# Two-layer perceiver block on 8 cores: the first gate product moves ahead of the row sums, small loads are packed, one ScalarE copy moves

### Which function is being tuned?

```python
def _L0_xattn_ref(x1, x2, x1_scale, x1_zp, x2_scale, x2_zp):
    q1 = fake_quant(x1, x1_scale, x1_zp)      # clip(round(x / s + z), 0, 255), then (q - z) * s
    q2 = fake_quant(x2, x2_scale, x2_zp)
    return jnp.matmul(q1, q2)

def _dequant(qweight, scales, qzeros, g_idx):  # 4-bit codes, 8 in an int32
    ...
    return (w.astype(scales.dtype) - z[g_idx].astype(scales.dtype)) * s

# last layer
h = jax.nn.silu(xf @ Wg) * (xf @ Wu)           # Wg, Wu: 1024 x 2752
out = h @ Wd                                   # Wd: 2752 x 1024

# the whole
x = x + _L0_xattn_ref(_layernorm(x), ctx, ...)   # ctx: 4 x 1024 x 1024
x = x + _L0_attn_ref(_layernorm(x), ...)
x = x + _L0_ffn_ref(_layernorm(x), ...)          # router, sign weights
x = x + _L1_xattn_ref(_layernorm(x), ctx, ...)
x = x + _L1_attn_ref(_layernorm(x), ...)
x = x + _L1_ffn_ref(_layernorm(x), ...)
```

### What does the change do?

It has three parts.

1. Small loads: `x`, `ident`, `swap` and the four quantisation parameters become one tensor of 772 columns and one load. Eleven later small loads become three: seven tensors in `later`, three in `l0`, and `scales0` by itself. The host lays the tensors side by side.
2. ScalarE: the copy of the transposed rows (`turn_scalar(0)`) stands ahead of the fourth activation of the context codes instead of behind it.
3. TensorE at the start of the gate stage: the product of unit 1 (it takes units 0 and 1) stands ahead of the scales of unit 17 and of the row sums; the scales of unit 18 stand between them. For steps 0 to 2 GpSimd's scales run one unit ahead and not three.

```diff
-SMALL = 16 * 11
+SMALL = 16 * 3
+FIRST_PARTS, FIRST_COLS = columns([HALF, P, P, 4])
+LATER_PARTS, LATER_COLS = columns([2 * PACK + ND, S, S, 32, 4, 96, 4])
+L0_PARTS, L0_COLS = columns([2 * HD0, HALF, KT * 8])
...
-            sp.dma_start(x[:], a["x"]).then_inc(x_in, 16)
-            for dst, src in ((ident[:], "ident"), (swap[:], "swap"), (par, "small")):
-                sp.dma_start(dst, a[src]).then_inc(const_in, 16)
+            sp.dma_start(first[:], a["first"]).then_inc(first_in, 16)
             for g in range(2, FIRST["q0"]):
                 load(g)
-            for dst, src in ((mask[:], "mask"), (rope.rearrange("p a c -> p (a c)"), "rope"), (blockmask, "blockmask"),
-                             (bias, "bias"), (scales0[0:8], "scales0"), (gate0.rearrange("p k e -> p (k e)"), "gate0"),
-                             (own[:], "own"), (iota[:], "iota"), (gT[:], "g_rows"), (spread_of[:], "spread_of"),
-                             (level, "level")):
+            for dst, src in ((later[:], "later"), (l0, "l0"), (scales0[0:8], "scales0")):
                 sp.dma_start(dst, a[src]).then_inc(small_in, 16)
...
-            def expand_below(limit):
+            def expand_below(limit, ahead=POOL_AHEAD):
 
-                while vec_next[0] < min(limit, NI) or pool_next[0] < min(limit + POOL_AHEAD, NI - 3):
+                while vec_next[0] < min(limit, NI) or pool_next[0] < min(limit + ahead, NI - 3):
                     if vec_next[0] in POOL_NO:
                         vec_next[0] += 1
-                    elif pool_next[0] < min(limit, vec_next[0]) + POOL_AHEAD and pool_next[0] < NI - 3:
+                    elif pool_next[0] < min(limit, vec_next[0]) + ahead and pool_next[0] < NI - 3:
                         expand(pool_next[0])
                         pool_next[0] += 3
                     else:
                         expand(vec_next[0])
                         vec_next[0] += 1
 
+            def gate_up(t):
+
+                j, m, q = UNIT_ITEMS[t]
+                if q == 1:
+                    made(M, t - 1)
+                made(M, t)
+                for c in range(4):
+                    w = w_four(t)[:, c % 2, c // 2] if q == 2 else w_pair(t - 1 + c // 2)[:, c % 2]
+                    ins = M.matmul(gu_bank(m, q - 1)[tile(c), 0:w.shape[1]], xT[:, j, 0:SOWN], w, start=(j == 0),
+                                   stop=(j == PACK - 1), skip_group_check=True)
+                ins.then_inc(gu_used, 3 - q)
...
-            for i in range(NW - 2, NW):
-                expand(i)
+            expand(NW - 2)
             M.wait_ge(xj_act, 1)
             M.wait_ge(xj_dve, 1)
+            gate_up(1)
+            expand(NW - 1)
+            expand_below(NW, 1)
             M.wait_ge(rows_set, 1)
...
-                expand_below(min(NP + EARLY, max(NW + 2 + 3 * t // 4, t + LEAD)))
-                j, m, q = UNIT_ITEMS[t]
-                if q == 0:
+                expand_below(min(NP + EARLY, max(NW + 2 + 3 * t // 4, t + LEAD)), POOL_AHEAD if t > 2 else 1)
+                _, m, q = UNIT_ITEMS[t]
+                if q == 0 or t == 1:
                     continue
...
-            for c in range(4):
+            for c in range(3):
                 code_relu(c)
             turn_scalar(0)
+            code_relu(3)
             split_hi("ctxT", 1)
...
-            V.wait_ge(x_in, 16)
+            V.wait_ge(first_in, 16)
             ln_stats(0)
-            V.wait_ge(const_in, 48)
+            V.wait_ge(first_in, 16)
```

More of the change, by code:

```diff
@@ L96, in used, with columns @@
     return USE_NO[FIRST[name] + count - 1]
+def columns(widths):
+    return [(sum(widths[:i]), w) for i, w in enumerate(widths)], sum(widths)
+FIRST_PARTS, FIRST_COLS = columns([HALF, P, P, 4])
+LATER_PARTS, LATER_COLS = columns([2 * PACK + ND, S, S, 32, 4, 96, 4])
+L0_PARTS, L0_COLS = columns([2 * HD0, HALF, KT * 8])
 class Chain:
@@ L125, in build @@
         V, A, M, G = nc.vector, nc.scalar, nc.tensor, nc.gpsimd
-        x = sb("x", [P, HALF], F32)
+        first = sb("first", [P, FIRST_COLS], F32)
+        x, ident, swap, par = (first[:, c:c + n] for c, n in FIRST_PARTS)
+        later = sb("later", [P, LATER_COLS], I32)
+        gT, mask, own, iota, blockmask, spread_of, level = (later[:, c:c + n] for c, n in LATER_PARTS)
+        mask, own, iota, blockmask, spread_of, level = (t.bitcast(F32) for t in (mask, own, iota, blockmask, spread_of, level))
         ln = sb("ln", [P, HALF], F32)
@@ L132, in build @@
         xTh, xTl = xT_split[:, 0], xT_split[:, 1]
-        ident = sb("ident", [P, P], F32)
         identh = sb("ident_bf16", [P, P], BF16)
-        swap = sb("swap", [P, P], F32)
-        own = sb("own", [P, S], F32)
-        mask = sb("mask", [P, S], F32)
         st = sb("st", [P, 192], F32)
@@ L176, in build @@
         split_hi_done, split_lo_done, w_used = sems("split_hi_done split_lo_done w_used")
-        const_in, small_in, x_in, pads_set = sems("const_in small_in x_in pads_set")
+        first_in, small_in, pads_set = sems("first_in small_in pads_set")
         dve_step, = sems("dve_step")
@@ L261, in xT_of @@
             return xT[:, k, :]
-        par = column(4)
         rcp1, rcp2, ss = column(1), column(1), column(1)
@@ L366, in build @@
         vblk = c1(KV0 * 64, F32).rearrange("p (j c) -> p j c", j=KV0)
-        rope = c1(2 * HD0, F32).rearrange("p (a c) -> p a c", a=2)
-        blockmask = column(4)
         sm_max, sm_sum = column(16), column(16)
@@ L373, in build @@
             "pt_dve0 av_done0 av_act0 av_dve0")
-        bias = c1(HALF, F32)
+        l0 = c1(L0_COLS, F32)
+        rope, bias, gate0 = (l0[:, c:c + n] for c, n in L0_PARTS)
+        rope = rope.rearrange("p (a c) -> p a c", a=2)
+        gate0 = gate0.rearrange("p (k e) -> p k e", k=KT)
         oscale = c1(HALF, F32)
         scales0 = c1(2 * D, F32).rearrange("p (a c) -> p a c", a=2)
-        gate0 = c1(KT * 8, F32).rearrange("p (k e) -> p k e", k=KT)
         routeT = c1(P, F32)
@@ L474, in build @@
         hot3 = Carve(region_a, at_hot3 * 2)(n_tables * P)
-        gT, iota = sb("gT", [P, n_tables], I32), sb("iota", [P, 32], F32)
-        spread_of, level = sb("spread_of", [P, 96], F32), column(4)
         gTf, gTn = column(n_tables), column(n_tables)
@@ L651, in _ @@
             G.memset(vblk.rearrange("p j c -> p (j c)"), 0.0).then_inc(pads_set, 1)
-            G.wait_ge(const_in, 48)
+            G.wait_ge(first_in, 16)
             G.tensor_copy(identh[:], ident[:]).then_inc(identh_set, 1)
@@ L704, in _ @@
                 if k == 2:
-                    M.wait_ge(const_in, 48)
+                    M.wait_ge(first_in, 16)
                     ln_swap(0)
@@ L1042, in _ @@
                     expand(i)
+            POOL_AHEAD = 3
+            vec_next, pool_next = [NW], [next(i for i in POOL_UNITS if i >= NW)]
+            def expand_below(limit, ahead=POOL_AHEAD):
+                while vec_next[0] < min(limit, NI) or pool_next[0] < min(limit + ahead, NI - 3):
+                    if vec_next[0] in POOL_NO:
+                        vec_next[0] += 1
+                    elif pool_next[0] < min(limit, vec_next[0]) + ahead and pool_next[0] < NI - 3:
+                        expand(pool_next[0])
+                        pool_next[0] += 3
+                    else:
+                        expand(vec_next[0])
+                        vec_next[0] += 1
+            def gate_up(t):
[8 more added lines that the diff above has]
+                ins.then_inc(gu_used, 3 - q)
             keep_warm(bank(5)[:, 256:512], 7)
@@ L1065, in _ @@
             ins.then_inc(xs_done, 1)
-            POOL_AHEAD = 3
-            vec_next, pool_next = [NW], [next(i for i in POOL_UNITS if i >= NW)]
-            def expand_below(limit):
-                while vec_next[0] < min(limit, NI) or pool_next[0] < min(limit + POOL_AHEAD, NI - 3):
-                    if vec_next[0] in POOL_NO:
-                        vec_next[0] += 1
-                    elif pool_next[0] < min(limit, vec_next[0]) + POOL_AHEAD and pool_next[0] < NI - 3:
[L1075 to L1079, removed]
             def zero_products(m, q):
@@ L1091, in _ @@
             for t in range(NP):
-                expand_below(min(NP + EARLY, max(NW + 2 + 3 * t // 4, t + LEAD)))
-                j, m, q = UNIT_ITEMS[t]
-                if q == 0:
+                expand_below(min(NP + EARLY, max(NW + 2 + 3 * t // 4, t + LEAD)), POOL_AHEAD if t > 2 else 1)
+                _, m, q = UNIT_ITEMS[t]
+                if q == 0 or t == 1:
                     continue
-                if q == 1:
-                    made(M, t - 1)
-                made(M, t)
                 if t == 2:
@@ L1105, in _ @@
                     zero_products(m, q - 1)
-                for c in range(4):
[L1107 to L1110, removed]
+                gate_up(t)
             expand_below(NP + EARLY)
@@ L1768, in shared_of @@
     gd[:, 0:RI] = f["L1_ffn_down_g_idx"].reshape(RI, PACK).T
```

(34 more changed lines are left out.)

### Where does the old version spend its time?

One profiled execution on the slowest core, in us unless ns is written; L12 is line 12 of the kernel. 1 busy time (PEld: TensorE's weight loads), 2 busy tenths in 40 slices (PEclk: granted clock), 3 DMA queues, 4 the chain that ended last, 5 costly groups with the idle time before them and its releaser, 6 DMA issues.

```text
span 465.6 us, 7575 instructions; the slowest of 8 cores (458.5 to 465.6 us)
## 1 busy us (share of the span) xinstructions
PE 427.5 (92%) x3181; PEld 208.5 (45%) x3203; DVE 257.0 (55%) x416; ACT 167.1 (36%) x295; POOL 82.2 (18%) x75
## 2 busy tenths in 40 slices
PE   1599899999999999899999999799999999899996
PEld 0265555663744433465555654233334324222331
DVE  2477646458634012565555552610278887698666
ACT  3278022321203113444444443013442204576360
POOL 0000000000003676730000000000000003386371
PEclk9979999999999999999999999899999999599999
DMA  8999999708428989999457999479999994000000
GB/s 199 306 343 295 334 334 345 274 1 253 201 93 294 336 283 317 331 346 342 170 182 250 324 362 316 195 253 273 348 329 353 339 351 164 0 1 3 1 1 13
DMA packets 17669, 110.05 MB, mean 236 GB/s; under 512 B 3363, under 2 KB 3795, under 8 KB 5195
## 3 DMA queue, kind: packets, MB, share of 16 engines
q1 hardware_dynamic: 17107, 105.60, 66.9%
q0 software_dynamic: 528, 3.97, 2.7%
HBM read 109.42 MB, written 0.13 MB: 235 GB/s over the span
## 4 chain that ended last, share of the span: by engine, by line
PE 76%; DVE 14%; ACT 3%; DMA 3%; issue 2%; SPq 2%; DVEq 0%
PE ps L193 27%; PE ps L322 8%; PE ps L325 7%; PE ps L905 6%; PE ps L1108 5%; PE ps L895 4%; PE ps L829 3%; DMA ring<-in_stream 3%; PE ps L1020 3%; DVE ring L1658 2%; PE ps L1135 2%; DVE region_c L1606 2%; DVE ring L1476 1%; DVE region_a L309 1%; PE ps L1026 1%
## 5 line engine op out<-in xcount | busy, mean ns | idle before, releaser
L193 PE MATMUL ps<-ring,xT 128*64 128x512 f32 (+1 forms) x432 | 94.4, 581 | 0.6 <-ACT xT L250 0.6
L322 PE MATMUL ps<-region_a 128*128 128x256 bf16 x384 | 47.3, 282 | 17.2 <-DVE region_a L309 15.2
L693 POOL TENSOR_TENSOR ring<-xT_split,region_c 128x1024 f32<-128x1024 bf16 x10 | 21.6, 2160 | 203.1 <-ACT region_c L1332 196.3
L193 PEld LDWEIGHTS ps<-ring,xT 128*64 128x64 f32 x432 | 29.7, 136 | 50.6 <-issue 47.1
L322 PEld LDWEIGHTS ps<-region_a 128*128 128x128 bf16 x384 | 38.3, 102 | 27.0 <-DVE region_a L309 15.7
L325 PE MATMUL ps<-region_a 128*128 128x512 bf16 x184 | 45.4, 393 | 0.9 <-issue 0.7
L1658 DVE TENSOR_TENSOR ring<-region_a,ps 128x1024 f32<-128x1024 uint8 (+1 forms) x36 | 37.1, 1067 | 8.6 <-PE ps L1020 5.0
L1271 ACT CAST region_a<-ps 128x512 bf16<-128x512 f32 (+1 forms) x48 | 21.4, 482 | 45.4 <-PE ps L895 45.4
L905 PEld LDWEIGHTS ps<-region_b,region_a 128*128 128x128 bf16 (+1 forms) x432 | 24.1, 97 | 14.8 <-issue 9.7
L193 PE MATMUL ps<-ring,region_a 128*64 128x512 f32 x128 | 30.8, 604 | 0.0
L1574 DVE TENSOR_TENSOR region_a<-ps,region_a 128x512 bf16<-128x512 f32 (+1 forms) x48 | 23.7, 549 | 11.7 <-ACT region_a L1271 11.7
(11 more groups left out here) (216 smaller groups left out, 575.6 us busy)
## 6 DMA issues: line engine op xcount, KB each, us to landing
ring<-in_stream SPq DMA_DIRECT2D x90, 1024.0 KB, 12.3
region_b<-in_stream SPq DMA_DIRECT2D x3, 1024.0 KB, 10.8
region_a<-in_qw POOLq DMA_DIRECT2D x1, 2752.0 KB, 13.4
ring<-in_stream SPq DMA_DIRECT2D x4, 512.0 KB, 7.6
region_c<-in_stream SPq DMA_DIRECT2D x2, 1024.0 KB, 11.6
region_a<-in_stream SPq DMA_DIRECT2D x1, 1024.0 KB, 7.2
region_b<-in_qd SPq DMA_DIRECT2D x1, 1024.0 KB
stage<-in_s_gu POOLq DMA_DIRECT2D x6, 144.0 KB, 7.0
```

The source lines that it names most:

```text
L193: ins = M.matmul(out[half(h), 0:n], lhs(c * kts + k), w[:, k, h * n:(h + 1) * n], start=(first and k == 0), stop=(last and k == kts - 1), ...
L322: ins = M.matmul(out[:, hh * 256:(hh + 1) * 256], wkv[w][:, k, head * P:(head + 1) * P], ctxT[a_][:, c % 2, k, :], start=(f and hh == 0), ...
L693: G.tensor_tensor(w_slot(i)[0:rows], code_sb[n % 2][0:rows], scale_sb[n % 2][0:rows], ALU.mult).then_inc(weight_pool, 1)
```

### How long did it take before?

| what | value |
|---|---|
| time, median of 3 runs | 468.32 us (467.93 to 468.36) |
| the profiled execution: time, span | 467.39 us, 465.6 us (core 4; the cores 458.5 to 465.6) |
| busy share of the span: TensorE, VectorE, ScalarE, GpSimd | 92%, 55%, 36%, 18% |
| 0 to 12 us: TensorE busy, DMA share, GB/s | 1.95 us, 0.80, 198 |
| 12 to 23 us: TensorE busy, DMA share, GB/s | 5.83 us, 0.97, 310 |
| 23 to 41 us: TensorE busy, granted clock | 17.73 us, 0.85 |
| 396 to 400 us: TensorE busy, VectorE busy, granted clock | 2.77 us, 2.59 us, 0.65 |
| 400 to 408 us: TensorE busy, VectorE busy, granted clock | 8.00 us, 5.63 us, 0.54 |
| 408 to 438 us: TensorE busy, VectorE busy, granted clock | 28.96 us, 24.90 us, 1.00 |
| chain of waits, share by engine | PE 76%, DVE 14%, ACT 3%, DMA 3%, issue 2%, SPq 2% |

### What did the forecast say?

The prediction took the kernel's start to be bound by its first loads, with later waits running through engines. It summed 1.7 + 0.1 + 1.2 = 3.0 us, from 468.32 to 465.3 us, range 463.2 to 467.6.

### What happened to the run time?

Faster: a run takes 0.77% less time than it did.

The changed kernel takes 464.23 us, median of 4 runs (463.48 to 464.69), against 468.34 us before (467.93 to 468.61): 4.1 us less, a ratio of 0.9923 with a 95% interval of 0.9901 to 0.9944, which is 2.6 to 4.6 us. Some executions fall into a slower state, in which the cores of one die show a lower granted clock; they are counted in the medians of this document, but not in its ratios, their intervals and the means over cores.

The account below looks back on a forecast made before the run.

Parts of the forecast that it names:

- the packed loads: Start: four small loads as one load bring the next whole chunk and TensorE's first pass 1.7 us earlier (1 to 2.5).
- ScalarE's copy: First pass: copying the transposed rows ahead of the fourth activation guards against waiting for it; 0 to 0.4 us, 0.1 summed.
- the gate stage: Gate stage's start: first product starts about 396.5 instead of 399.91 us, the second near 401 instead of 402.2; gain 1.2 us.
- The eleven later loads: Small loads after the first ones: they stand ahead of chunks for which nobody waits, so their packing counts 0.
- The slower kernel that I feared: Loads bandwidth-bound, packing gains nothing; half-clock first gate product delays row sums and unit 17 by 1.9 us: 469.5 us; slower 0.07.

### Why was the prediction right in direction and range, and where it was off?

I forecast 465.3 us with a range of 463.2 to 467.6, as a sum of 1.7 us for the packed loads, 0.1 for ScalarE's copy and 1.2 for the gate stage. Measured were 464.23 us from 468.34: 4.1 us instead of 3.0, with an interval of 2.6 to 4.6 us that holds 3.0 too.

**The main cause is the gate stage.** Two pairs of kernels differ in its two edits alone. With ScalarE's copy moved in both and the loads as before, the time went from 467.15 to 464.37 us (ratios to the kernel before 1.0003 and 0.9945), and the mean span of the eight cores fell by 1.8 us. With the loads packed in both and the copy in its old place, on a chip with a lower clock, it went from 472.20 to 471.37 us (0.9984 and 0.9968), and the mean of the cores fell by 1.4 us. With the loads packed on top of the first pair the time came to 463.17 us (kernel before in the same runs: 466.75), and the mean fell by another 0.6 us. The copy alone took nothing off the time (467.15 against 466.75, ratio 0.9978 to 1.0029) and 0.2 us off the mean. So of the 2.6 us that the mean of the cores lost in all, the gate stage carries 1.4 to 1.8; its share of the slowest core's time, 0.8 us in one pair and 2.8 in the other, is known less well.

**Part of the agreement is luck.** The sum counted what one core gains, 3.0 us. The cores gained 2.6 in the mean, with packing smaller than forecast (0.4 to 0.6 us instead of 1.7) and the gate stage larger, so two errors cancelled in part. The time fell by more than that mean because the slowest core stands less far above it: in the executions behind the ratio of 0.9916 it was 4.0 us above the mean of the eight before and 2.6 us after. The forecast had no term for that.

**Packing, forecast 1.7 us.** It does what was said: in the profiled executions the latest core begins to use the first whole chunk at 18.2 to 19.3 us in four kernels with the first load packed, against 20.0 to 20.9 in three without, all on chips of like clock (means 18.6 and 20.5), 1.9 us earlier. The mean over all cores moves by 0.6 us only (17.7 to 17.0). The time kept about 1.2 us of it with the copy moved, and packing alone, on the chip of lower clock, gave a ratio of 0.9984 (0.9952 to 1.0015). The term was somewhat too large, and a gain on the latest core is not all kept, since the slowest core at the end need not be the one that started late. Some of it also goes back into waits: in the changed kernel's first profile three cores waited up to 1.31 us for the stream just before the gate stage, in the kernel before one did, 0.89 us.

The eleven later loads, whose issue took SyncE from 15.9 to 38.7 us before and 15.96 to 17.48 us after, were put at nothing, and that was not settled. With only them packed (and both other parts) the kernel had a ratio of 0.9940 (0.9909 to 0.9970), beside 0.9945 with no load packed, on another chip. But in its one profile the cores began to use the first whole chunk at 17.50 us in the mean, like those of the fully packed kernels on that chip (17.54 and 17.41) and ahead of the unpacked one (18.31), so the later loads may have part in the earlier chunk. The Trainium skill ("DMA: Bandwidth & Descriptors", Specifications) puts the least size for line rate at 512 B; the packed kernel moves the same 110.05 MB with 1,907 packets under 512 B instead of 3,363. The earlier chunk agrees with that, but no run parts the small rows from the number of loads. With only the first four loads apart there are 2,083 such packets, so most of the small ones belong to the later loads.

**The copy, forecast 0.1 us.** Right for the loads as they were before: on cores whose first pass ran early it stood behind an activation that waited for its chunk, and TensorE with it; moving it took the mean stretch from the transposes to the second statistics from 11.99 to 11.59 us, and the slowest core was not among them. The forecast read the wait from the slowest core alone. With the loads packed and the copy in its old place, the slowest core of the profiled execution was one that waited: 3.27 us behind the copy, a granted clock of 0.69 over the 11 us around that wait, and 14.68 us for a stretch that takes 11.33 without it. The kernel with everything but the copy's move had a ratio of 0.9968 (0.9935 to 1.0001), against 0.9916 (0.9887 to 0.9946) with it, on different chips. So once the loads are packed the copy may be worth more than the 0 to 0.4 us that I gave it; how much stays open.

**The gate stage, forecast 1.2 us.** At the full clock it is 1.24 us: 44.97 us before, 43.73 after, from the last layer norm's statistics to the last gate product. But on some cores TensorE's granted clock falls to half beside this stage. There the old order took 46.73 to 47.03 us (all five such cores in the two kernels with the old order on chips of like clock, mean 46.90, spells of 6.8 or 10.2 us), among them the slowest core of each. With the product first it took 44.37 to 44.49 us on 12 of the 15 such cores of four kernels, with spells of 3.4 us, and 46.45 to 46.52 on the other three, with spells of 10.2 us. The gain goes with the length of the spells: where both orders had one of 10.2 us it is 0.5 us, and the 2.4 us are between cores whose spells are of different length. Whether the new order shortens the spells is not shown. On the chip of lower clock three cores of a kernel with the old order had spells of 3.4 us too and took 45.71 to 46.05 us, where cores with such spells took 44.37 to 44.96 us in the new order. The prediction counted one size for every core; the runs show 0.5 to 2.5 us. No experiment changed the clock by itself, so the link from the cores with a spell to the time is argued and not shown.

**The reason given was half of it.** I said the gain came from the product that moves ahead of the scales and the row sums. The runs show that it comes from one wait of 1.11 us, TensorE behind ScalarE's copy ahead of scales that nobody needed yet, and that either edit removes it: with the early product alone the stage took 43.72 to 43.73 us at the full clock and the kernel 463.41 us, with the scales held back alone 43.76 to 43.79 us and 463.23, with both 43.73 us and, on another chip, 463.17. At the full clock the second edit is redundant, not additive. In a spell of half clock of 3.4 us the early product did more (44.37 to 44.49 us, against 44.85 and 44.93 on two cores with the scales held back alone).

**The slower kernel that I feared did not come.** It was to come from the first gate product delaying the negated row sums and the second product, 469.5 us in all. They did wait behind the first product, but that product filled time that had been a wait: the second product came 8.26 us after the statistics instead of 9.29 at the full clock, and 9.70 us instead of 10.92 on the slowest cores, in the spell. That is the 1.2 us of the forecast.

### What carries over to other kernels?

When an engine works through a fixed order, look in the row just before the first useful instruction of a stage for work that is ahead of its need and waits for a buffer; holding it back and moving the useful work ahead of it are two cures of one wait, so count the wait once. Read such a term at both levels of TensorE's clock if the trace shows both among the cores, since the time is that of the slowest. A repair that helps only cores which are not the slowest is worth little in the time, however large its wait looks on them; but another part of the same change can make one of them the slowest, so read the wait on every core and not on the slowest alone. And where the time is that of the slowest of eight cores, take the mean of the eight beside it: it parts what every core gains from what only the last one does.

### What did the runs show of the hardware?

The same stage of the same kernel, on different cores of one execution, had no spell of half clock, one of 3.4 us or one of 10.2 us, and took 43.7, 44.4 or 46.5 us accordingly (the changed kernel in its first profile). In the kernel before, cores with and without a spell had been equally busy before it, 4.70 of 5.00 us. And of the chips of the experiments one granted 0.970 of the full clock to TensorE in the mean and ran the kernel before in 473.56 us, the other two 0.986, with 466.75 and 467.01 us: 1.4% apart, more than the whole change of 0.8%.
